# The order of work in the first score steps and at the entry of the node stage of a graph layer

**Trace summary.** One profiled execution on the slowest core, in us unless ns is written; L12 is line 12 of the kernel. 1 busy time (PEld: TensorE's weight loads), 2 busy tenths in 40 slices (PEclk: granted clock), 3 DMA queues, 4 the chain that ended last, 5 costly groups with the idle time before them and its releaser, 6 DMA issues.

```text
span 1661.9 us, 31044 instructions
## 1 busy us (share of the span) xinstructions
PE 1598.9 (96%) x10349; PEld 1438.5 (87%) x10349; DVE 1511.2 (91%) x4615; ACT 1314.5 (79%) x2419; POOL 1270.7 (76%) x1281
## 2 busy tenths in 40 slices
PE   5889999999989999999999999999999999999997
PEld 5778888866779999999999999999999999999997
DVE  5688889789469999999999999999999999999996
ACT  3677777545568888888888888888888888888884
POOL 7666764277678888888888888888888888888883
PEclk9999999999999999999999999999999999999999
DMA  5989695264367777777777777777777777777751
GB/s 177 346 302 358 231 334 214 57 191 125 121 119 176 169 180 172 179 176 174 176 171 177 168 182 174 178 175 171 176 170 180 171 180 176 175 174 171 174 131 66
DMA packets 95280, 303.91 MB, mean 183 GB/s; under 512 B 16236, under 2 KB 21834, under 8 KB 95120
## 3 DMA queue, kind: packets, MB, share of 16 engines
q0 software_dynamic: 42336, 138.54, 41.3%
q1 hardware_dynamic: 52784, 163.38, 28.2%
HBM read 134.61 MB, written 118.53 MB: 152 GB/s over the span
## 4 chain that ended last, share of the span: by engine, by line
PE 71%; DMA 1%; DVE 0%; issue 0%; POOL 0%; POOLq 0%; DVEq 0%
PE banks L979 34%; PE banks L968 32%; PE banks L954 5%; DMA vt<-agg_scratch 1%; POOL agg_scratch L1240 0%; DVE d_zx_stats L1105 0%; DVE d_zt_lo L1061 0%; DVE d_y_stats L1094 0%; POOLq L1337 0%; DVE vt L1086 0%; DVE d_zx_stats L1109 0%; DVEq L1337 0%; DVE d_zx_stats L1122 0%; DVE d_zx_stats L1117 0%; DVE d_zx_mv L1125 0%
## 5 line engine op out<-in xcount | busy, mean ns | idle before, releaser
L979 PE MATMUL banks<-d_w_hi,d_act_hi 128*128 128x256 f32 x1564 | 457.4, 292 | 0.0
L979 PE MATMUL banks<-d_w_lo,d_act_hi 128*128 128x256 f32 x1564 | 442.0, 283 | 0.0
L979 PE MATMUL banks<-d_w_hi,d_act_lo 128*128 128x256 f32 x1564 | 441.6, 282 | 0.0
L1176 ACT ACTIVATE vt<-vt,d_zx_nmr,d_zx_rstd 128x256 f32<-128x256 f32 x391 | 222.8, 594 | 149.0 <-POOL d_zx_nmr L1295 149.0
L968 PE MATMUL banks<-d_zt_hi,d_w_hi 128*128 128x512 f32 (+1 forms) x784 | 307.0, 392 | 3.4 <-DVE d_zt_lo L1061 3.3
L968 PE MATMUL banks<-d_zt_lo,d_w_hi 128*128 128x512 f32 (+1 forms) x784 | 306.6, 391 | 0.0
L968 PE MATMUL banks<-d_zt_hi,d_w_lo 128*128 128x512 f32 (+1 forms) x784 | 305.6, 390 | 0.0
L979 PEld LDWEIGHTS banks<-d_w_hi,d_act_lo 128*128 128x128 f32 x1564 | 298.9, 191 | 0.0
L979 PEld LDWEIGHTS banks<-d_w_hi,d_act_hi 128*128 128x128 f32 x1564 | 298.5, 191 | 0.0
L979 PEld LDWEIGHTS banks<-d_w_lo,d_act_hi 128*128 128x128 f32 x1564 | 297.9, 190 | 0.0
L1277 POOL TENSOR_TENSOR vt<-vt,d_g_row 128x1024 f32<-128x1024 f32 x98 | 289.3, 2952 | 2.9 <-ACT vt L1176 2.9
(11 more groups left out here) (167 smaller groups left out, 3552.5 us busy)
## 6 DMA issues: line engine op xcount, KB each, us to landing
agg_scratch<-vt SPq DMA_DIRECT2D x100, 512.0 KB
vt<-in_x SPq DMA_DIRECT2D x97, 512.0 KB, 4.2
vt<-agg_scratch POOLq DMA_DIRECT2D x97, 512.0 KB, 5.5
vt<-vt POOLq DMA_DIRECT2D x97, 512.0 KB, 7.5
out<-vt SPq DMA_DIRECT2D x97, 512.0 KB, 2.9
a_xd<-in_x,a_idx POOLq DMA_INDIRECT x98
a_xs<-in_x,a_idx POOLq DMA_INDIRECT x98
score_scratch<-a_score SPq DMA_DIRECT2D x98, 4.0 KB
```

The source lines that it names most:

```text
L979: ins = nc.tensor.matmul(Y[s % 2][:, j, :], a[:, c, j * P:(j + 1) * P], w[:, c, :], start=False, stop=(c == KF - 1 and w is w2_lo), skip_g ...
L1176: ins = nc.scalar.activation(zn[gz % 2][:, j, :], z[gz % ZR][:, j, :], ACT.Identity, bias=zx_nmr[:, at % NR, 0, j:j + 1], scale=zx_rstd[:, ...
```

**Starting point.**

| what | before |
|---|---|
| median of three runs | 1663.91 us |
| the profiled execution, its own time | 1663.69 us |
| its span | 1661.9 us |
| TensorE busy | 1598.9 us (96%) |
| VectorE busy | 1511.2 us (91%) |
| ScalarE busy | 1314.5 us (79%) |
| GpSimd busy | 1270.7 us (76%) |
| share of TensorE in the chain that ended last | 71% |

**Reference program.**

```python
h = relu(layernorm(x))
Q, K, V = h @ Wq, h @ Wk, h @ Wv                      # 8 heads of 32
scores = einsum('ehd,ehd->eh', Q[dst], K[src]) * SCALE
w = softmax of scores over the edges of one dst
agg = zeros.at[dst].add(V[src] * w)
out = layernorm(h + agg @ Wo + bo) * g1 + b1
ffn = gelu(out @ w1 + b1f) @ w2 + b2f                 # 256 -> 512 -> 256
y = x + layernorm(out + ffn) * g2 + b2
```

**Modification.** In the score stage three programs change. VectorE takes the destination statistics of group 2 one step earlier, and in steps 0 to 3 takes the source statistics of group s + 2 before the source low parts of group s + 1. ScalarE, in steps 0 to 3, normalises all four source blocks of group s + 1 after the high part of the destination rows, where it had done two before each key copy. GpSimd's gathers from group 4 on wait for earlier marks of TensorE. The bound AHEAD was 24 and is now written EG - 1, which is 24 too.

At the entry of the node stage TensorE issues 58 + 8 + 8 + 8 + 8 unused products (48 + 22 before), each lot of 8 behind another mark; VectorE takes the low parts of group 0 before the statistics of group 1; and in step 0 ScalarE puts two gelus and the seeding of Y before the normalisation of group 1, while TensorE puts group 1's transposes later.

```diff
@@ -112,7 +112,7 @@
         sem("a_std_done"), sem("a_guess_done"), sem("a_square_done"), sem("a_slope_done"))
     cols_done = sem("a_cols_done")
     WARM, IDLE = 30, 18
-    FIRST, SETTLED, AHEAD = -2, 4, 24
+    FIRST, SETTLED = -2, 4
 
     def there(g):
         return 0 <= g < EG
@@ -173,9 +173,9 @@
                     elif g == 3 and n == GT:
                         pool.wait_ge(t_done[1], 2)
                     elif g > XG and n == 0:
-                        pool.wait_ge(v_done, KD * (g - XG - 1) + KD)
+                        pool.wait_ge(k_done, 2 * (g - XG - 1) + 1)
                     elif XG < g < EG - 1 and n == GT:
-                        pool.wait_ge(k_done, 2 * (g - XG) + 1)
+                        pool.wait_ge(t_done[1], g + 1 - XG)
                     if g >= XG and j == 0:
                         pool.wait_ge(h_done[side], g + 1 - XG)
                     at = g * 2 * GT + n
@@ -266,17 +266,16 @@
                     statistics(1, (1,))
                     low_part(0, 1)
                     inverse_root(1)
+                    statistics(2, (0,))
                 elif s < SETTLED:
                     products(s)
                     low_part(s + 1, 0)
                     head_sums(s)
-                    if s == 0:
-                        statistics(2, (0,))
+                    statistics(s + 2, (1,))
                     low_part(s + 1, 1)
-                    statistics(s + 2, (1,))
                     inverse_root(s + 2)
                     statistics(s + 3, (0,))
-                elif s < AHEAD:
+                elif s < EG - 1:
                     statistics(s + 2, (1,))
                     inverse_root(s + 2)
                     products(s)
@@ -284,7 +283,7 @@
                     head_sums(s)
                     statistics(s + 3, (0,))
                     low_part(s + 1, 1)
-                elif s == EG - 1:
+                else:
                     messages.first_messages(dve)
                     messages.first_totals(dve)
                     products(s)
@@ -352,17 +351,17 @@
                         ins.then_inc(h_done[side], 1)
 
             for s in range(FIRST, EG):
-                if SETTLED <= s < AHEAD:
+                if s >= SETTLED:
                     normalise(s + 1, 1, (0, 1, 2, 3))
                     root(s + 2)
-                elif 0 <= s < SETTLED:
-                    normalise(s + 1, 1, (0, 1))
                 key_copy(s, 0)
-                if -1 <= s < SETTLED:
+                if s == -1:
                     normalise(s + 1, 1, (2, 3))
                 key_copy(s, 1)
                 high_part(s + 1, 0)
-                if SETTLED <= s < AHEAD:
+                if 0 <= s < SETTLED:
+                    normalise(s + 1, 1, (0, 1, 2, 3))
+                if s >= SETTLED:
                     normalise(s + 2, 0, (0, 1, 2, 3))
                 if s == 10:
                     act.wait_ge(shared.places_free, 2)
@@ -727,7 +726,7 @@
     N_IN = 16 * (2 + len(vectors))
     FIRST, LAST = -3, NG + 1
     PREP = 8
-    HEAT, HEAT_END = 48, 22
+    HEAT, HEAT_STEP = 58, 8
     X_FREE = (5, 6, 7, 9, 11, 13)
 
     def there(g):
@@ -941,7 +940,11 @@
 
         heat(HEAT)
         pe.wait_ge(agg_in[0], 16)
-        heat(HEAT_END)
+        heat(HEAT_STEP)
+        pe.wait_ge(zmv_done, 1)
+        heat(HEAT_STEP)
+        pe.wait_ge(zx_nmr_done, 1)
+        heat(HEAT_STEP)
 
         def transposes(g, k):
             if there(g):
@@ -968,7 +971,8 @@
                             ins = nc.tensor.matmul(FF[:, turn % FB, 0:w_n], w[:, k, c * P:(c + 1) * P], a[:, k, 0:w_n],
                                                    start=(k == 0 and p == 0), stop=(k == KD - 1 and p == 2))
                     ins.then_inc(f_done, 1)
-            transposes(s + 1, 0)
+            if s != 0:
+                transposes(s + 1, 0)
             if there(s):
                 pe.wait_ge(seeded, s + 1)
             for c in range(KF):
@@ -979,8 +983,12 @@
                             ins = nc.tensor.matmul(Y[s % 2][:, j, :], a[:, c, j * P:(j + 1) * P], w[:, c, :],
                                                    start=False, stop=(c == KF - 1 and w is w2_lo),
                                                    skip_group_check=True)
-                if c == 1:
+                if s == 0 and c == 0:
+                    transposes(s + 1, 0)
+                if c == (2 if s == 0 else 1):
                     transposes(s + 1, 1)
+            if s == -1:
+                heat(HEAT_STEP)
             if there(s):
                 ins.then_inc(ffn_done, 1)
 
@@ -1099,6 +1107,9 @@
             centre((0, 1))
             low_part(s, 0)
             centre((2, 3))
+            if s == -1:
+                z_low_part(0, 0)
+                z_low_part(0, 1)
             if there(gz):
                 dve.wait_ge(agg_in[gz % ZR], 16 * (gz // ZR + 1))
                 for j in range(node_blocks(gz)):
@@ -1115,7 +1126,8 @@
                 ins.then_inc(zmv_done, 1)
             if late(gx):
                 nc.vector.bn_stats(zx_stats[:, r, 1, 2, :], xt[gx % XR][:, 2, :]).then_inc(xstats_done, 1)
-            z_low_part(s + 1, 0)
+            if s != -1:
+                z_low_part(s + 1, 0)
             low_part(s, 2)
             if late(gx):
                 if node_blocks(gx) == GT:
@@ -1126,7 +1138,8 @@
                 ins.then_inc(xmv_done, 1)
             low_part(s, 3)
             output((0, 1))
-            z_low_part(s + 1, 1)
+            if s != -1:
+                z_low_part(s + 1, 1)
             output((2, 3))
 
     def scalar(act):
@@ -1208,19 +1221,31 @@
                     w_n = node_blocks(s + 1) * P
                     nc.scalar.activation(zt_hi[:, k, 0:w_n], turned(s + 1, k)[:, 0:w_n], ACT.Identity).then_inc(hi_done, 1)
 
-            norm_z((0, 1))
-            gelu(0)
-            high_part(0)
-            norm_z((2,))
-            gelu(1)
-            norm_z((3,))
-            if there(s):
-                act.wait_ge(u_done, s + 1)
-                if s >= 2:
-                    act.wait_ge(o_done, s - 1)
-                nb = node_blocks(s)
-                nc.scalar.activation(Y[s % 2][:, 0:nb], u[s % 2][:, 0:nb], ACT.Identity).then_inc(seeded, 1)
-            high_part(1)
+            def seed_y():
+                if there(s):
+                    act.wait_ge(u_done, s + 1)
+                    if s >= 2:
+                        act.wait_ge(o_done, s - 1)
+                    nb = node_blocks(s)
+                    nc.scalar.activation(Y[s % 2][:, 0:nb], u[s % 2][:, 0:nb], ACT.Identity).then_inc(seeded, 1)
+
+            if s == 0:
+                gelu(0)
+                high_part(0)
+                gelu(1)
+                seed_y()
+                norm_z((0, 1))
+                high_part(1)
+                norm_z((2, 3))
+            else:
+                norm_z((0, 1))
+                gelu(0)
+                high_part(0)
+                norm_z((2,))
+                gelu(1)
+                norm_z((3,))
+                seed_y()
+                high_part(1)
             gelu(2)
             high_part(2)
             z_high_part(0)
```

**Predicted.** The prediction took TensorE to bound the kernel in both changed places, except for a few waits. It summed 4.5 us in the score stage and 2.6 us at the node entry to 7.1 us, giving 1657 us, range 1653.5 to 1662.5.

**After the run.** New time over old: 0.990, so faster.

The changed kernel took 1646.99 us (median of five runs, 1646.19 to 1647.89) against 1663.83 us before (five runs, 1663.03 to 1664.6): 16.8 us less, a ratio of 0.990 with a 95% interval of 0.9886 to 0.9915. The forecast was 1657 us, with a range of 1653.5 to 1662.5.

A forecast was written before the change was run, and what follows sets the result against it.

The forecast's parts named there:

- The gathers issued earlier free nothing that TensorE waits for: Score stage: GpSimd's earlier gather marks take away no wait of TensorE, so no gain was counted for them.
- The orders in steps 0 to 3: Score steps 0 to 3: statistics and key copies put ahead bring destination low parts earlier, 1.0 to 1.3 us each, some 4.5.
- The feared cost of the late source rows: First score steps: later normalisation costs over 1 us each; with group 1's delay starving node steps, about 1668 us.
- the early and fast group 0: Node entry: TensorE begins 1.4 us earlier and its first twelve products save 2.3 us at the high clock, 3.7 together.
- 1.1 given back: Node entry: about 1.1 us lost to new waits of group 1's transposes and second low part; 2.6 us stay.
- The 2.3 us of clock: Node entry: group 0's first twelve products take 2.8 us at the kept high clock, not 5.05, gaining 2.3 us.
- both gains reach the end: Whole kernel: TensorE is the engine of almost all of the last chain, so 4.5 and 2.6 us both reach the end.

The follow-up runs named there:

- the warming alone: Only the unused (warming) products at the node entry issued in lots, rest as in the kernel before: 1663.76 us against 1663.02, ratio 1.0000.

**Why the prediction was wrong.**

The kernel became 16.8 us faster where 7 were forecast. The main cause of the outcome lies in the score stage: its part of the change alone took 1647.0 us against 1663.5, 16.5 us less, while the node entry's part alone took 1662.4, about 1 us less and not resolved. In the score stage there are two causes of about equal size, and the forecast saw one.

**The step that failed: "The gathers issued earlier free nothing that TensorE waits for".** The earlier gather marks alone made the kernel 8.4 us faster (1655.06 us against 1663.49), half of the whole. They did it in score steps 5 to 24, which took 210.3 us in place of 218.0, with steps 1 to 4 unchanged. GpSimd issued the source gathers only once K of a step was half done; in one case read from the trace GpSimd was done with the last of four 9.6 us into a step of 10.7, and its rows came 6.25 us after that. From step 4 on VectorE takes the statistics of these rows first thing in a step, so it waited (10.3 us from 86 to 200 us), the low parts came late behind it, and TensorE waited (5.5 us). In the changed kernel these waits are 0.8 and 0.9 us. With the source mark some 3 us later than the new one the kernel took 1657.98 us against 1663.02, which is 5.0 us of the 8.4, with VectorE's wait at 5.7 us: the gain follows the hour of the gathers. The forecast had looked at the waits of the first steps only, 20 to 110 us, where VectorE's one wait for gathered rows was one of 4.9 us before step 0. The first for source rows in a step ended at 110.50 us, just behind that stretch. The later steps it took to be set by TensorE. Steps 5 to 24 took 218.0 us, 10.9 on average, where steps without such a wait mostly took 10.4; with the gather marks alone they still took 10.5 on average.

**The orders in steps 0 to 3: right mechanism, term too small.** The forecast gave 4.5 us, 1.0 to 1.3 from each of four steps. The two orders alone brought 7.3 us (1656.15 us against 1663.49), and steps 1 to 4 became 8.5 us shorter, 2.1 each. The forecast had named the waits, 6.6 us for normalised destination rows in four of these steps and 5.5 us for low parts in six waits, and took 4.5 of these 12.1 us as the gain, with no working for the rest. From 20 to 110 us of the changed kernel all of the 6.6 are gone and 2.3 of the 5.5. It gave one price to two moves that act apart: VectorE's order alone (1657.82 us against 1662.90) brought 5.1 us and ended the waits for normalised rows, and ScalarE's alone (1659.98 us) brought 2.9 us and took those for low parts from 5.5 to 1.7 us. The feared cost of the late source rows was 1.0 us of waits by TensorE's products (3.7 us by its weight loads, which overlap products), inside that sum.

**The node entry: the early and fast group 0 was right, its price was not.** The forecast was 3.7 us gained at group 0, 1.1 given back, 2.6 kept. Group 0 did start 1.5 us sooner, counted from the first table load, and its first twelve products took 2.74 us in place of 5.05, so 3.8 us were gained there. The 2.3 us of clock are in part luck of the profile: over nine profiles with the old node entry these twelve took 2.87 to 5.29 us. But group 1's first product came only 1.1 us sooner and group 2's 1.0: 2.8 us were given back. So the price was 2.8 us where the forecast had 1.1. The time between was not TensorE's. It is set by group 1's own chain, from VectorE's statistics over GpSimd's root and ScalarE's normalisation to the transposes, and TensorE at half clock had simply filled it. What shows it: with the old node entry group 1 began 30.26 us after the first table load where the twelve products took 2.87 us, and 30.25 where they took 4.44; with the low parts first and the warming, but the old order behind them, TensorE waited 4.5 us and the kernel was 3.65 us slower; and with group 1's root freed of statistics that it does not need, TensorE's wait for the rows went and group 1 began 0.73 us sooner, though group 2 kept only 0.2 of that. With the warming alone the time did not move (1663.76 us against 1663.02), but the half clock came back behind a wait there, so that run does not test it. What the whole part is worth stays small and unresolved: group 2's first product came 42.2 to 43.0 us after the table load in nine profiles with the old node entry and 41.5 to 42.0 in three with the new one, and on top of the new score stage the part changed nothing in the time (1646.99 us with it, 1647.00 without). What gave the rest back in the second node step was not taken apart, nor were the 0.6 us of the message stage, which differs by as much between kernels that share its code.

**That both gains reach the end** was right: from group 2's first product to the end both kernels take 1166.2 us. The reason given was weaker than it looked: the chain that ended last, 71% of the span on TensorE, is followed back only to about 446 us, just before the first table load, and so says nothing of what bounds the score stage.

**What to carry to other kernels.**

Gathers that stand in one queue are released by the latest of all their marks: moving one mark brought 2.2 us, the other 0.1, both 8.4. So read the queue's own waits and move the marks together. When a step averages above the best step of its kind (10.9 us against 10.4 here), look at the waits of that stretch too before calling its engine the limit: some of the difference may be waiting (here it fell to 10.5). A stretch at half clock costs only as much as the chain of the next group leaves: 2.3 us of clock, got back at the node entry, went into waits. And a clock that differs from profile to profile of the same code is not a cost to be read from one profile.

**What the runs showed of the hardware.**

The rows of a gather of 128 rows came late by more than its issue: GpSimd is busy 0.95 us with one and issues the next 1.25 us after the first, but with DMA engines busy 0.81 of the time (290 GB/s, from 86 to 200 us) the last of a group's four was usable only 5.7 to 6.3 us after GpSimd had finished it, in the five cases in that stretch where VectorE waited for it.

In the kernel with the warming and the low parts first, after 4.47 us without a product, TensorE was granted 0.50 of its clock, the lower of its two levels, 1.2 GHz, for the next stretch (475 to 480 us), where it had 1.00 before. With the warming alone a wait of 1.94 us was followed by 0.50 too, about 1 us after the products had begun again. In the changed kernel the waits of 1.25 and 0.89 us were followed by no fall: the granted clock stayed at 1.00 from 449 to 470 us. The Trainium skill, page TensorE: Matmul & The Clock Gate, section What's actually happening, says that the clock follows how busy the engine has been recently; these rows agree.
